# Fifty-two small fp32 tiles in place of two bf16 matmuls in TensorE's warm-up

## Chip, cores and metric

The kernel runs on one core of one Trainium2 chip. The metric is the device time of one execution in microseconds (us). TensorE (PE), its weight loads (PEld), VectorE (DVE), ScalarE (ACT), GpSimd (POOL) and the DMA queues work at the same time and wait for each other by semaphores.

## What is computed

A deformable 3x3 convolution (dilation 2, two offset groups) on a group-normalised image, a causal attention and a top-2 mixture of eight experts, each added to its input:

```python
x = x + _L0_conv_ref(_gn(x), L0_conv_offset_w, L0_conv_offset_b, L0_conv_weight)   # x: 8 x 32 x 16 x 16
t = _to_tokens(x)
t = t + _L1_attn_ref(_ln_t(t), L1_attn_Wq, L1_attn_Wk, L1_attn_Wv)
t = t + _L1_ffn_ref(_ln_t(t), L1_ffn_router_w, L1_ffn_router_b, L1_ffn_expert_w, L1_ffn_expert_b)
x = _from_tokens(t, x)
```

The first step of the deformable convolution is an ordinary grouped convolution that gives, for each of the nine taps, two offsets and a mask (`om` in the reference). Everything after it needs these.

## The kernel before

The batch is cut into T = 2 halves of four images; four images with 32 channels fill the 128 partitions, and weights are block-diagonal over the four images. Tokens of an image are cut in two halves, so there are four token blocks `a`.

Each engine has one instruction stream, written out by hand, and takes it strictly in that order; semaphores tie the streams together. What matters here is the beginning of these streams.

- DVE zeroes the tile `zerob` (128 x 512 bf16, line 638), takes the statistics of the group norm (lines 642 to 644, with the power of -0.5 on POOL, line 353), and writes two of the three shifted copies of the normalised image into `XS`, a part of the tile `conv_in` (line 653). ACT writes the third (line 447).
- PE waits only for `zerob` and then runs `keep_warm(7, 10)` (line 896): ten bf16 matmuls of 128x128 weights on 512 columns, all of them zeros, into bank 7 of PSUM, which nobody reads. Behind them stand six calls of `offset_conv` (line 906) for the token blocks 0 and 1, three fp32 matmuls of 216 columns each. Then come transposes of the image rows (line 923) into banks 4 and 5, the convolution's first third for block 2, transposes of the sampling columns (line 952) and the broadcasts over partitions (line 970).
- DVE, after an expansion of the image rows into `XR` (line 657, a part of the tile `S`), adds the bias to the convolution of block 0 (line 666) and makes the sampling weights of it (lines 674 to 684), then the same for block 1. POOL does a part for each block (lines 371 to 377) and then expands the second half of the rows (line 384).
- PE's transposes at line 952 wait for these weights of both blocks. From there on PE samples the image (line 1002), with broadcasts (line 970) in between, applies the convolution's taps (line 1012), and goes on to attention (lines 1100 to 1140) and experts (lines 1165 to 1203).

In the trace an fp32 matmul leaves two weight loads and two MATMUL records, a bf16 one leaves one of each. So the 18 matmuls of the first six `offset_conv` calls are 36 records.

The warm-up in the code:

```python
def keep_warm(at, n):
    for _ in range(n):
        mm(bank(at), zerob[:, 0:P], zerob[:], start=True, stop=True)
```

Of the kernel before, what the change touches and what calls it, by code (L numbers as in the profile page):

```python
# [1 line left out]

# [1 line left out]

# [2 lines left out]

F32 = mybir.dt.float32  # L20
# [5 lines left out]

P = 128
# [26 lines left out]


# [8 lines left out]


def shape_constants():

    c = np.zeros((P, NCONST), np.float32)
    p = np.arange(P)

    def put(name, a):
        lo, hi = CONST[name]
        c[:a.shape[0], lo:hi] = a.reshape(a.shape[0], -1)

    put("ident", np.eye(P))
    put("bgmask", (p[:, None] // CG == np.arange(BG)[None]).astype(np.float32))
    put("bmask", (p[:, None] // C == np.arange(B4)[None]).astype(np.float32))
    put("negx", -(p % W)[:, None])
    k = np.arange(KK)
    gx = (p % W)[:, None] + 2 * (k % KS)[None] - PAD  # L80
    put("gridx", np.repeat(gx[:, :, None], BG, 2))
    gy = (np.arange(HALVES)[None, :, None] * (H // HALVES) + (p // W)[:, None, None]
          + 2 * (k // KS)[None, None] - PAD)
    put("gridy", np.repeat(gy[..., None], BG, 3))
    put("rows", np.tile(np.arange(H), (P, 1)))
    sel = np.zeros((PARTS, KG, BG, KG, BG, CG))
    for i in range(KG):
        for j in range(BG):
            sel[:, i, j, i, j, :] = 1
    put("sel", sel.reshape(PROWS, KG * P))  # L90
    put("causal", np.where(p[None, :] > p[:, None], -NEG, 0.0))
    put("rank", np.tile(E - np.arange(E), (P, 1)))
    return c


def hybrid_block(nc, x, offset_w, offset_b, conv_w, attn_w, router_w, router_b, expert_w, expert_b, consts, out):
    with ExitStack() as ctx:
        def sb(name, shape, dt=F32):
            return ctx.enter_context(nc.sbuf_tensor(name, shape, dt))

        def sem(name):
            return ctx.enter_context(nc.semaphore(name))


# [39 lines left out]

        def carve(buf, at, shape):

            n = int(np.prod(shape))
            names = " ".join(f"d{i}" for i in range(len(shape)))
            sizes = {f"d{i}": v for i, v in enumerate(shape)}
            return buf[:, at:at + n].rearrange(f"p ({names}) -> p {names}", **sizes), at + n  # L150


# [4 lines left out]

        GX, _ = carve(conv_in, 0, (KK, HW))
        soft = sb("soft", [P, T, 2 * B4 * SCORES])

# [20 lines left out]

        LG, LG2, eq, oh1, oh2, G, GR = (sb(n, [P, T, NT, E]) for n in ("LG", "LG2", "eq", "oh1", "oh2", "G", "GR"))
        m1, m2, mr, em2, den = (sb(n, [P, T, NT]) for n in ("m1", "m2", "mr", "em2", "den"))

        PS = ctx.enter_context(nc.psum_tensor("PS", [P, 8 * NB], F32))

        def bank(i, n=1):
            return PS[:, i * NB:(i + n) * NB]

        def const(name):  # L190
            return K[:, CONST[name][0]:CONST[name][1]]

        def const_to_cast(name):
            return KCAST[:, CONST[name][0] - NKEEP:CONST[name][1] - NKEEP]


        OMP = bank(0, 4).rearrange("p (a n) -> p a n", a=TH)[:, :, 0:3 * QC]
        FLAG = PS[0:1, 7 * NB:7 * NB + P]

        def ctp(i, n):  # L200

            return bank(i).bitcast(BF16)[0:PROWS, 0:n * 2 * HW].rearrange("p (q k n) -> p q k n", q=n, k=2)


        PART_STEPS = [[(slice(0, 1), 7), (slice(1, 3), 0), (slice(3, 4), 1)]] * T
        NSTEPS = len(PART_STEPS[0])

# [3 lines left out]

# [13 lines left out]

        ident = const("ident")


# [22 lines left out]

        def sems(*names):

            return [[sem(f"{n}{t}") for t in range(T)] for n in names]

# [10 lines left out]

# [3 lines left out]

        NG = KS * HALVES

        GROUPS_BEFORE = ((NG + 4, NG + 2), (T * NG, T * NG))
        Q_ROW = (1, 3, 2)

        def unit_bank(n, q):
            return bank(6 if q == 0 else 4 + (3 * n + q - 1) % 2)[:, 0:UNIT]

        ROW_BANK = (4, 5, 4, 5, 7, 2, 0, 1)

        def s_bank(v, half):

            return bank(v % 2 * 2 + half)[:, 0:HH * KS * W]

        def shifted(t, kx):

            shift = 2 * kx - PAD
            lo, hi = max(0, -shift), W - max(0, shift)  # L290
            src = X[:, t].rearrange("p (h w) -> p h w", h=H)[:, :, lo + shift:hi + shift]
            return src, XS[:, kx, t, PAD:PAD + H, lo:hi]

        def taps(th, q):

            return Q[:, th, q].rearrange("p a k n -> p a (k n)")[:, :, 0:QC]

        def parts_of(th, q):

            return [QP[:, th, q, :, i].rearrange("p a q k n -> p a (q k) n") for i in range(PARTS)] + [  # L300
                v[:, th, q].rearrange("p a q k n -> p a (q k) n") for v in (Q, QR)]

        def per_expert(a):
            return a.unsqueeze(2).broadcast_to([P, NT, E])

        def gates(eng, link, t):

            s = share_step[t]
            link(eng.tensor_tensor(oh2[:, t], oh2[:, t], per_expert(em2[:, t]), ALU.mult), s)
            link(eng.tensor_tensor(oh1[:, t], oh1[:, t], oh2[:, t], ALU.add), s)  # L310
            link(eng.tensor_tensor(G[:, t], oh1[:, t], per_expert(den[:, t]), ALU.mult), gates_ready[t])

            link(eng.tensor_tensor(GR[:, t], G[:, t], per_expert(ls_rstd[:, t]), ALU.mult), s)

        block = ctx.enter_context(nc.Block())


        @block.sync
        def _(sp):
            x_v = x.rearrange("(t b) c h w -> t (b c) (h w)", t=T)  # L320
            for t in range(T):
                sp.dma_start(X[:, t], x_v[t]).then_inc(x_in[t], 16)
            for ky in range(KS):
                taps_k = slice(KS * ky, KS * ky + KS)
                sp.dma_start(OW[:, taps_k], offset_w[:, taps_k]).then_inc(ow_in[ky], 16)
            sp.dma_start(K[:], consts[:, 0:NKEEP]).then_inc(const_in, 16)
            sp.dma_start(OB[:], offset_b).then_inc(ob_in, 16)
            sp.dma_start(KCAST[:], consts[:, NKEEP:]).then_inc(cast_in, 16)
            sp.dma_start(CW[:], conv_w).then_inc(cw_in, 16)
            sp.dma_start(AW[:], attn_w).then_inc(aw_in, 16)  # L330
            sp.dma_start(EW[:], expert_w).then_inc(ew_in, 16)
            sp.dma_start(RW[:], router_w).then_inc(rw_in, 16)
            sp.dma_start(RB[:], router_b).then_inc(rb_in, 16)
            sp.dma_start(EB[:], expert_b).then_inc(eb_in, 16)

            out_v = out.rearrange("(t b) c h w -> t (b c) (h w)", t=T)
            for t in range(T):
                sp.wait_ge(y_ready[t], 1)
                sp.dma_start(out_v[t], Y[:, t]).then_inc(out_done, 16)
            sp.wait_ge(out_done, 16 * T)  # L340


        @block.gpsimd
        def _(pool):
            pool.memset(half_pow[:], -0.5).then_inc(half_ready, 1)

            pool.memset(XS, 0.0).then_inc(xs_pads, 1)
            pool.memset(Q[:].rearrange("p a q k n -> p a q (k n)")[:, :, :, QC:], 0.0).then_inc(q_pads, 1)

# [5 lines left out]

# [4 lines left out]

            def link(ins, s):

                count[s.name] = count.get(s.name, 0) + 1
                ins.then_inc(s, 1)
                pool.wait_ge(s, count[s.name])

            def sample_columns(th):

                pool.wait_ge(om_ready, th.stop)
                n = th.stop - th.start  # L370
                link(pool.tensor_tensor(taps(th, 0), OM[:, th, 1], const("gridx").unsqueeze(1).broadcast_to([P, n, QC]),
                                        ALU.add), q1_step)
                p0, p1, p2, q, r = parts_of(th, slice(0, 1))
                link(pool.tensor_copy(p0, q), q1_step)
                link(pool.tensor_tensor(r, q, p0, ALU.subtract), q1_step)
                link(pool.tensor_copy(p1, r), q1_step)
                pool.tensor_tensor(p2, r, p1, ALU.subtract).then_inc(px_parts[th.start // HALVES], 1)

# [3 lines left out]

# [5 lines left out]


# [16 lines left out]

            pool.memset(VA[:, :, :, C:C + 1], 1.0).then_inc(ones_column, 1)
            pool.memset(LS[:, :, :, C:C + 1], EPS).then_inc(eps_column, 1)

# [3 lines left out]

# [11 lines left out]

# [5 lines left out]
            n = E // 2  # L431
# [4 lines left out]


        @block.scalar
        def _(act):

# [7 lines left out]

# [4 lines left out]

# [3 lines left out]

# [4 lines left out]

            def tents(n):

                act.wait_ge(px_done, n + 1)
                if n >= NTX:
                    act.wait_ge(wxy_ready, 3 * (n - NTX + 1))
                act.activation(TX[:, n % NTX], unit_bank(n, 0), ACT.Abs, bias=const("negx")).then_inc(dist_x, 1)  # L468
                act.wait_ge(dist_x, n + 1)
                act.activation(TX[:, n % NTX], TX[:, n % NTX], ACT.Relu, bias=1.0, scale=-1.0).then_inc(tent_x, 1)  # L470

            def samples_out(v):

# [6 lines left out]

            def general(t):

# [13 lines left out]

# [12 lines left out]

# [5 lines left out]

# [6 lines left out]

# [8 lines left out]

# [4 lines left out]


            def th_of(t):
                return slice(HALVES * t, HALVES * t + HALVES)

# [3 lines left out]

            def qkv_out(t):
                act.wait_ge(qk_done[t], 1)

# [9 lines left out]

            def exps(t, b):

# [5 lines left out]

# [3 lines left out]

            def experts_out(t, b):  # L570

# [3 lines left out]

# [5 lines left out]

# [3 lines left out]

# [3 lines left out]

# [36 lines left out]


# [3 lines left out]

            def link(ins, s):

# [3 lines left out]

            dve.memset(zerob[:], 0.0).then_inc(zero_ready, 1)

# [5 lines left out]

# [8 lines left out]

# [6 lines left out]

            def offsets(a):

# [3 lines left out]


# [7 lines left out]

                link(dve.tensor_tensor(taps(th, 3), taps(th, 2), taps(th, 1), ALU.subtract), q_step)
                link(dve.tensor_tensor(taps(th, 3), taps(th, 3), ME[:, th], ALU.add), q_step)

# [5 lines left out]

# [4 lines left out]

            def weight_tents(n):

# [6 lines left out]

# [4 lines left out]

            def general(t):

# [11 lines left out]

# [24 lines left out]

# [5 lines left out]

            dve.tensor_reduce(dymax[:], OM[:, :, 0, :], AX.XY, ALU.max, apply_absolute_value=True).then_inc(dy_max, 1)  # L750
            weight_tents(3)

# [9 lines left out]


            def th_of(t):
                return slice(HALVES * t, HALVES * t + HALVES)

            def flat(a, t):
                return a[:, th_of(t)].rearrange("p a b c -> p (a b c)")

            def tok(a, t):  # L770
                return a[:, th_of(t)].rearrange("p a b c -> p (a b) c")

            def per_token(a):
                return a.unsqueeze(2).broadcast_to([P, NT, C])

            def conv_tokens(t):

# [3 lines left out]

            def center(t, n):

# [8 lines left out]

            def normalize(t):

# [3 lines left out]

            def maxima(t, b):

# [4 lines left out]

            def attended(t):

# [4 lines left out]

# [6 lines left out]

# [5 lines left out]

            def choose_first(t):

# [6 lines left out]

            def choose_second(t):

                link(dve.tensor_tensor(LG2[:, t], LG2[:, t], per_expert(m2[:, t]), ALU.subtract), gate_step[t])
                first_zero(t, LG2, oh2, chosen)

            def denominators(t):  # L840

                dve.wait_ge(gate_exp[t], 2)
                link(dve.reciprocal(den[:, t], den[:, t]), den_ready[t])

            def mix(b):

# [4 lines left out]

# [34 lines left out]


        @block.tensor
        def _(pe):
            mm = pe.matmul  # L890
            pe.wait_ge(zero_ready, 1)

            def keep_warm(at, n):

                for _ in range(n):
                    mm(bank(at), zerob[:, 0:P], zerob[:], start=True, stop=True)

            def offset_conv(a, ky):

# [10 lines left out]

            def transpose_rows(r):

# [12 lines left out]

# [6 lines left out]

# [4 lines left out]

            def transpose_parts(t, i):

# [15 lines left out]

            def broadcast(n, q):

# [15 lines left out]

            def sample(v, beside, start=0):


# [17 lines left out]

# [12 lines left out]

            def conv_taps(t, half):

# [6 lines left out]

            def general(t):

# [28 lines left out]

            keep_warm(7, 10)
# [14 lines left out]

            def weights(n):

                return [(broadcast, n, q) for q in range(1, NQ)]

# [18 lines left out]


# [7 lines left out]

# [7 lines left out]

# [4 lines left out]

            def scores(t, b):

# [12 lines left out]

# [9 lines left out]

            def weigh_values(t, b):

# [8 lines left out]

# [7 lines left out]

            def experts(t, b):

# [13 lines left out]

# [6 lines left out]

            def add_transposed(t, a, src):

                return mm(YP[t][:, a * P:a * P + P], src.rearrange("p b c -> p (b c)"), ident, start=False, stop=False,
                          skip_group_check=True)

            def open_result(t):

# [8 lines left out]

            def add_bias(t):

# [4 lines left out]

            def sum_experts(a):

# [6 lines left out]

            def close_result():

# [5 lines left out]

# [56 lines left out]


def blocks_on_diagonal(w, n):

# [4 lines left out]


def layouts(a):

    f = np.ascontiguousarray

# [6 lines left out]

    def columns(v):

# [4 lines left out]

# [21 lines left out]


# [10 lines left out]
```

## Time and profile before

| | |
|---|---|
| median of 2 runs | 125.75 us (125.75 to 125.76) |
| span of the profiled execution, first to last instruction | 123.4 us |
| time around the span, against that median | 2.35 us |
| PE busy | 109.4 us, 89% of the span |
| DVE, ACT, POOL busy | 66.8, 50.3, 37.2 us |
| mean granted TensorE clock | 0.961 of full speed |

The profiled execution has no separate time beside its span; the runs agree within 0.01 us, so it is taken as 125.75 us, 2.35 us more than its span. In the rows, `PE` is the matmul side of TensorE and `PEld` its weight loads. A row gives start or window, busy time, engine, line of the kernel, operation, what it writes and reads, and how many records it stands for. The ends of matmuls are modelled and reach a little into the next one, so the distance between starts says more than a single duration. The chain of waits is the work that ended last, followed back from the end.

### The profile page before, as it was taken

The numbers are of one execution on the slowest core, as the hardware profiler recorded it, in microseconds if no ns is written. First come the engines' busy times: TensorE is split into PE (matmuls) and PEld (weight loads), VectorE is DVE, ScalarE is ACT, GpSimd is POOL, SyncE is SP. The second block draws the span as 40 slices with busy tenths as digits, with TensorE's granted clock in tenths as the row PEclk, the third lists the DMA queues.
The fourth block names the chain that finished last, engine by engine and source line by source line (L and its number), as shares of the span: only waits on it lengthen the run. The fifth ranks groups of instructions, "written<-read, shape, count | busy, mean of one in ns | idle before, by whom it ended". The sixth has DMA issues, their size and how long they took to land.

```text
span 123.4 us, 2262 instructions
## 1 busy us (share of the span) xinstructions
PE 109.4 (89%) x842; PEld 96.7 (78%) x843; DVE 66.8 (54%) x153; ACT 50.3 (41%) x112; POOL 37.2 (30%) x69
## 2 busy tenths in 40 slices
PE   6999643799999998999999999999989989999821
PEld 2499532788799897997998989999779988977711
DVE  1858897516345640554551740034706859799980
ACT  4300530705225438756360021991457865412111
POOL 6308393004878800000000410000500040795520
PEclk9999999558999999999999999999999999999995
DMA  4997000000000000000000000000000000000011
GB/s 95 334 372 270 0 0 0 5 0 0 0 0 11 0 0 0 0 5 3 0 5 0 0 8 0 5 0 0 0 0 5 3 0 0 0 0 5 0 43 43
DMA packets 2221, 3.74 MB, mean 30 GB/s; under 512 B 512, under 2 KB 1440, under 8 KB 2208
## 3 DMA queue, kind: packets, MB, share of 16 engines
q1 hardware_dynamic: 2208, 3.57, 8.4%
q8 instruction: 8, 0.13, 0.4%
q14 instruction: 5, 0.04, 0.1%
HBM read 3.30 MB, written 0.26 MB: 29 GB/s over the span
## 4 chain that ended last, share of the span: by engine, by line
PE 62%; DVE 22%; DMA 4%; issue 4%; ACT 3%; SPq 2%; POOL 1%; DVEq 0%
PE PS L1002 21%; PE PS L970 8%; PE PS L1012 7%; PE PS L906 6%; PE PS L1119 5%; DMA K<-consts 4%; DVE QR L682 3%; PE PS L1140 3%; DVE MO L884 2%; PE PS L1131 2%; PE PS L988 2%; DVE oh L824 2%; DVE LG L832 2%; DVE soft L848 2%; PE PS L923 1%
## 5 line engine op out<-in xcount | busy, mean ns | idle before, releaser
L1002 PE MATMUL PS<-WXY,XB 128*128 128x144 f32 (+2 forms) x208 | 35.6, 292 | 0.0
L700 DVE SCALAR_TENSOR_TENSOR WXY<-PS,TX 128x384 f32<-128x384 f32 x36 | 19.1, 555 | 21.6 <-PE PS L970 21.2
L1002 PEld LDWEIGHTS PS<-WXY,XB 128*128 128x128 f32 x208 | 28.2, 190 | 1.6 <-issue 1.6
L412 POOL TENSOR_TENSOR ls_rstd<-ls_var,half_pow 128x8 f32<-128x8 f32 x4 | 6.6, 1658 | 57.5 <-DVE ls_var L791 57.5
L906 PE MATMUL PS<-conv_in 128*128 128x216 f32 x72 | 16.9, 388 | 0.3 <-ACT conv_in L447 0.3
L970 PE MATMUL PS<-CT,selb 120*128 120x128 bf16 x144 | 15.9, 228 | 0.9 <-ACT TX L468 0.8
L906 PEld LDWEIGHTS PS<-conv_in 128*128 128x128 f32 x72 | 14.4, 214 | 1.0 <-DVE conv_in L653 0.8
L970 PEld LDWEIGHTS PS<-CT,selb 120*128 120x128 bf16 x144 | 12.1, 105 | 3.0 <-issue 2.2
L468 ACT ACTIVATE TX<-PS,K 128x384 f32<-128x384 f32 x12 | 6.9, 579 | 10.2 <-PE PS L970 10.0
L477 ACT ACTIVATE S<-PS 128x384 f32<-128x384 f32 x12 | 5.2, 490 | 9.2 <-PE PS L1002 9.2
L803 DVE TENSOR_REDUCE smin<-PS 128x1 f32<-128x128 f32 (+1 forms) x16 | 4.9, 352 | 7.5 <-PE PS L1121 7.4
L1012 PE MATMUL PS<-CW,S 128*128 128x128 f32 x72 | 8.5, 276 | 0.0
L1012 PEld LDWEIGHTS PS<-CW,S 128*128 128x128 f32 x72 | 8.2, 192 | 0.0
L1165 PE MATMUL PS<-EW,LT 128*128 128x256 f32 x32 | 7.7, 384 | 0.0
L1119 PE MATMUL PS<-KT,QT 128*128 128x128 f32 x48 | 7.4, 290 | 0.0
L1140 PEld LDWEIGHTS PS<-VA,soft 128*128 128x128 f32 x48 | 6.0, 191 | 1.4 <-ACT soft L568 1.2
L456 ACT ACTIVATE ME<-OM 128x72 f32<-128x72 f32 x4 | 1.1, 263 | 14.5 <-DVE OM L666 14.5
L1140 PE MATMUL PS<-VA,soft 128*128 128x33 f32 x48 | 6.4, 271 | 0.5 <-ACT soft L568 0.4
L1119 PEld LDWEIGHTS PS<-KT,QT 128*128 128x128 f32 x48 | 6.6, 191 | 0.1
L568 ACT ACTIVATE soft<-PS 128x384 f32<-128x384 f32 x8 | 3.9, 490 | 6.3 <-PE PS L1131 6.2
L470 ACT ACTIVATE TX<-TX 128x384 f32<-128x384 f32 x12 | 6.3, 523 | 0.4
L451 ACT ACTIVATE XB<-PS 128x512 f32<-128x512 f32 x8 | 4.6, 589 | 4.1 <-PE PS L923 4.0
(137 smaller groups left out, 167.4 us busy)
## 6 DMA issues: line engine op xcount, KB each, us to landing
conv_in<-offset_w SPq DMA_DIRECT2D x3, 324.0 KB, 4.1
CW<-conv_w SPq DMA_DIRECT2D x1, 576.0 KB, 6.2
EW<-expert_w SPq DMA_DIRECT2D x1, 512.0 KB, 7.1
KCAST<-consts SPq DMA_DIRECT2D x1, 384.0 KB, 5.3
X<-x SPq DMA_DIRECT2D x2, 128.0 KB, 2.1
out<-Y SPq DMA_DIRECT2D x2, 128.0 KB, 1.7
AW<-attn_w SPq DMA_DIRECT2D x1, 192.0 KB, 6.3
K<-consts SPq DMA_DIRECT2D x1, 190.5 KB, 4.5
```

Source lines behind the costliest of these rows:

```text
L412: pool.tensor_tensor(ls_rstd[:, t], ls_var[:, t], half_pow[:], ALU.pow).then_inc(ln_pow[t], 1)
L468: act.activation(TX[:, n % NTX], unit_bank(n, 0), ACT.Abs, bias=const("negx")).then_inc(dist_x, 1)
L470: act.activation(TX[:, n % NTX], TX[:, n % NTX], ACT.Relu, bias=1.0, scale=-1.0).then_inc(tent_x, 1)
L477: act.activation(S[:, t, KS * ky:KS * ky + KS, half * P:half * P + P].rearrange("p k (h w) -> p k h w", h=HH), s_bank(v, half).rearrange(" ...
L700: dve.scalar_tensor_tensor(WXY[:, v % 3, Q_ROW.index(q), :, half * P:half * P + P], unit_bank(n, q).rearrange("p (k n) -> p k n", k=KS), - ...
L906: ins = mm(OMP[:, a], XS[:, kx, t, row:row + HH].rearrange("p h w -> p (h w)"), OW[:, k], start=k == 0, stop=k == KK - 1)
L970: ins = mm(unit_bank(n, q)[:, kx * P:kx * P + P], selb[:, k % KG], CT[:, q, k // KG, t, half * P:half * P + P], start=True, stop=True)
L1002: ins = mm(s_bank(v, half)[:, (lo - half * HH) * KS * W:(hi - half * HH) * KS * W], XB[:, t, r], w, start=False, stop=False, skip_group_ch ...
L1012: ins = mm(TOK[t][:, half * P:half * P + P], S[:, t, k, half * P:half * P + P], CW[:, k], start=k == 0, stop=k == KK - 1)
L1119: mm(SC[t][b][:, (hq + j) * P:(hq + j + 1) * P], QT[:, t, hq * P:hq * P + P], KT[:, t, b, j * P:j * P + P], start=True, stop=j < hq)
L1140: ins = mm(AOP[t][:, hq * B4 + b], PT[t][:, b, (hq + j) * P:(hq + j + 1) * P], VA[:, HALVES * t + j, b], start=j == 0, stop=j == hq)
L1165: ins = mm(EX[t][b][:, half * E * O:half * E * O + E * O], LT[:, HALVES * t + half], EW[:, b], start=True, stop=True)
```

## The change

PE's warm-up has eight of the bf16 matmuls instead of ten, and behind them 52 fp32 matmuls on the same zeros (the tile read as 128 x 256 fp32), which use a part of the 128x128 array each:

- 12 of 32 rows by 128 columns of the array, on 128 moving columns: three rounds over four tiles that lie one below the other, each with a PSUM bank of its own (4 to 7)
- 8 of the same tiles on 256 moving columns: two rounds over four
- 24 of 32x32, on 144 moving columns: two rounds over twelve (four rows of tiles by three columns of them)
- 8 of 128 rows by 32 columns, on 144 moving columns: two rounds over four side by side, all in bank 4

Each has its own weight load, no wait and no semaphore. Nothing reads what they write. The other engines' streams are the same. Apart from blank lines the whole diff is:

```diff
-            keep_warm(7, 10)
+            zerof = zerob[:].bitcast(F32)
+            def tiled_warm(shape, tiles, n, rounds):
+                k, m = shape
+                for _ in range(rounds):
+                    for i, j in tiles:
+                        mm(bank(4 + i)[m * j:m * j + m, 0:n], zerof[k * i:k * i + k, 0:m], zerof[k * i:k * i + k, 0:n],
+                           start=True, stop=True, skip_group_check=True)
+            keep_warm(7, 8)
+            tiled_warm((32, P), [(i, 0) for i in range(4)], P, 3)
+            tiled_warm((32, P), [(i, 0) for i in range(4)], 2 * P, 2)
+            tiled_warm((32, 32), [(i, j) for j in range(3) for i in range(4)], 144, 2)
+            tiled_warm((P, 32), [(0, j) for j in range(4)], 144, 2)
```

The start of PE's stream before; `zerob` is the warm-up, `conv_in` the offset convolution, and a row counts matmuls as written, not records:

```order
0 L888 UNCONDITIONAL_BRANCH
1 L896 MATMUL PS<-zerob 128x512 x10
2 L906 MATMUL PS<-conv_in 128x216 x18
3 L923 MATMUL PS<-K,S 128x128 x16
4 L906 MATMUL PS<-conv_in 128x216 x3
5 L952 MATMUL PS<-identb,QP 120x128 x16
6 L970 MATMUL PS<-CT,selb 128x128 x12
```

The same place now; line numbers differ since blank lines went, and L726 is what L906 was:

```order
0 L712 UNCONDITIONAL_BRANCH
1 L718 MATMUL PS<-zerob 128x512 x8
2 L856 MATMUL PS<-zerob 128x128 x12
3 L856 MATMUL PS<-zerob 128x256 x8
4 L856 MATMUL PS<-zerob 32x144 x32
5 L726 MATMUL PS<-conv_in 128x216 x18
6 L741 MATMUL PS<-K,S 128x128 x16
7 L726 MATMUL PS<-conv_in 128x216 x3
8 L766 MATMUL PS<-identb,QP 120x128 x16
9 L782 MATMUL PS<-CT,selb 128x128 x12
```

Three groups of rows stand now between the warm-up that stayed and the offset convolution; nothing else changed its place.

## Rows read from the trace of the kernel before

**Rows 1.** The page: busy tenths in 40 slices of the span.

```profile
PE   6999643799999998999999999999989989999821
PEclk9999999558999999999999999999999999999995
```

**Rows 2.** Windows: from:to, length, busy (records) by engine, granted clock, DMA share, GB/s.

```profile
1.19:4.62 3.43, 3.43 (x9) 1.22 (x10) 1.51 (x7) 1.02 (x2) 2.07 (x4) 1.00 0.75 222
5.50:12.31 6.81, 6.81 (x38) 6.77 (x39) 4.71 (x9) 0.80 (x2) 2.96 (x7) 1.00 0.90 324
16.84:20.59 3.75, 0.00 (x0) 0.00 (x0) 3.63 (x3) 0.60 (x1) 2.67 (x1) 1.00 0.00 0
21.69:28.51 6.82, 6.11 (x28) 5.44 (x29) 2.20 (x5) 2.19 (x4) 0.00 (x0) 0.50 0.01 2
28.51:33.00 4.49, 4.49 (x38) 3.78 (x36) 2.17 (x5) 2.36 (x5) 3.15 (x10) 1.00 0.00 0
```

**Rows 3.** Timeline, start to 16 us: the warm-up and what follows it on PE and PEld.

```profile
4.15 0.15 PEld L896 LDWEIGHTS PS<-zerob 128*128 128x128 bf16 x1 [0.28 <-issue]
4.58 0.12 PEld L896 LDWEIGHTS PS<-zerob 128*128 128x128 bf16 x1 [0.28 <-issue]
...
4.82 0.38 PE L896 MATMUL PS<-zerob 128*128 128x512 bf16 x1
5.50 6.81 PE L906 MATMUL PS<-conv_in 128*128 128x216 f32 x36 [0.30 <-ACT conv_in L447]
```

**Rows 4.** Chain of waits, 3 to 22 us: start, us, what.

```profile
3.06 4.47 DMA K<-consts
...
7.62 1.50 DVE S L657
9.12 0.82 issue
9.94 0.38 DVE OM L666
...
12.50 0.42 DVE QR L682
...
13.59 0.39 DVE OM L666
...
16.02 3.76 DVE QR L682
...
20.59 0.88 PE PS L952 x12
```

**Rows 5.** Timeline around 16 us: the two long operations on POOL and DVE.

```profile
15.81 3.70 POOL L384 TENSOR_TENSOR S<-conv_in,K 128x2048 f32<-128x2048 f32 x1
16.02 3.75 DVE L682 TENSOR_TENSOR QR<-Q,QP 128x240 f32<-128x240 f32 x1
```

**Rows 6.** Chain of waits, later: PE stretches whose records stand close together.

```profile
25.79 0.64 PE PS L970 x6
...
28.67 0.34 PE PS L970 x6
...
63.26 4.07 PE PS L1012 x36
...
72.12 0.74 PE PS L1002 x6
...
91.49 0.87 PE PS L1100 x4
```

**Rows 7.** Timeline of PE, 109 to 113 us: matmuls on a part of the array.

```profile
109.83 0.38 PE L1172 MATMUL PS<-K,G 128*32 128x128 f32 x2
110.05 1.89 PE L1165 MATMUL PS<-EW,LT 128*128 128x256 f32 x8
111.87 0.69 PE L1196 MATMUL PS<-GT,EB 32*128 32x256 f32 x2
112.50 0.94 PE L1203 MATMUL PS<-K,soft 128*128 128x128 f32 x6
```

**Rows 8.** Timeline of PE, 23 to 32 us: the same operation at either clock.

```profile
23.32 2.47 PE L906 MATMUL PS<-conv_in 128*128 128x216 f32 x6
...
26.22 2.45 PE L906 MATMUL PS<-conv_in 128*128 128x216 f32 x6
...
28.84 1.31 PE L906 MATMUL PS<-conv_in 128*128 128x216 f32 x6
...
30.33 1.31 PE L906 MATMUL PS<-conv_in 128*128 128x216 f32 x6
```

## Prediction

> **What bounds the kernel now.** I read the slices of the page first. PE is at nine tenths or more in most of them, with a dip in the fifth to seventh slice; the clock row falls to half in the eighth and ninth [rows 1]. So PE sets the time from about 20 us on, and before that something else does. The windows show what: PE is idle from 16.84 to 20.59 us, while DVE is busy for 3.63 of these 3.75 us [rows 2]. The chain of waits then names the path through the beginning: the constants' DMA lands at 7.53 us, DVE expands the rows (line 657), from 9.94 it makes the sampling weights of block 0, from 13.59 those of block 1, and its last long step runs from 16.02 to 19.78; only then can PE go on, at 20.59 [rows 4]. PE's offset convolution is not on that chain. It starts at 5.50, when ACT has written the last shifted copy, and its 36 records take 6.81 us, the first half of them until about 5.50 + 3.41 = 8.9, with the tail of the last record about 9.0 [rows 3]. DVE reads that half at 9.94, since it is still at line 657 [rows 4]. So the convolution has 0.9 us of slack there, and no more. For block 1 there is more: ready at 12.31, read at 13.59.
>
> The warm-up itself lies beside the loads and the group norm. It starts at 1.19, its ninth matmul starts at 4.58 and its tenth at 4.82, and it is over by 5.20; PE then stands until 5.50 [rows 3]. The page has no clock record for the first microseconds and prints full speed there, but the matmuls tell: from 4.15 to 4.58 is 0.43 us for 512 columns, the lower level of 1.2 GHz, and from 4.58 to 4.82 is 0.24 us, the upper one of 2.4 GHz [rows 3]. The eight that stay are the ones that ran at 1.2 GHz, in the same place, so I take the clock to rise at the same moment as before, just as they end. What is added then runs at 2.4 GHz.
>
> **The change part by part.** *Removed:* the two matmuls at 4.58 and 4.82. They lie wholly before 5.50, and PE waits there for ACT. On the path this gives nothing; it makes room for 5.50 - 4.58 = 0.92 us of other work.
>
> *Added:* 52 fp32 matmuls, 104 records, before the convolution on an engine that takes matmuls in order. No row shows several tiles of the array in turn, so I bound their time from the nearest rows [rows 6]. A record of 128 fp32 columns stands 4.07 / 36 = 0.113 us behind the one before, one of 144 columns 0.74 / 6 = 0.123 us, one of 256 columns 0.87 / 4 = 0.218 us, each on the whole array. One after the other:
>
> - 12 matmuls of 128 columns: 24 x 0.113 = 2.71 us
> - 8 of 256 columns: 16 x 0.218 = 3.49 us
> - 32 of 144 columns: 64 x 0.123 = 7.87 us
> - sum 14.1 us
>
> That is the upper end. The lower end has the tiles of one round all beside each other, so that a round costs one matmul: 3 x 0.226 + 2 x 0.436 + (2 + 2) x 0.246 = 2.5 us. Between them stands what the trace shows of PE's fastest pace with a weight load for each record: 0.34 / 6 = 0.057 us in the broadcasts of line 970 [rows 6], which for 104 records makes 5.9 us. A further reason from the rows sets the middle: a matmul on one tile has two records, and on a 32x128 tile too the second follows the first, 0.63 us for both from 111.87 to 112.50 [rows 7]. If the first record of a tile may run beside the second of the tile before, but not ahead of it, each matmul costs one record: half of 14.1, 7.0 us. I take that, as it lies nearest to the 5.9 us of the pace that a row does show, and keep 2.5 and 14.1 as the ends.
>
> *Change of tile shape:* the 32x128 matmul of line 1196 took 0.63 us up to the next one on the whole array, where two records of 256 columns take 2 x 0.218 = 0.44 [rows 6, 7]: 0.19 us more for going to a part of the array and back. The 128x32 pair of line 1172 took 110.05 - 109.83 = 0.22 us, the price of two 128-column records, so it shows no such cost [rows 7]. I count 0.19 us for three changes of shape (to 32x128, to 32x32, to 128x32) and nothing for the last: 0.6 us.
>
> *Sum:* the added stretch is 7.0 + 0.6 = 7.6 us and ends at 4.58 + 7.6 = 12.2. The convolution starts at 12.2 instead of 5.50, 6.7 us later. Of these 0.9 is the slack before DVE's read at 9.94; the rest, 5.8 us, is on the path. DVE's work for block 0 then starts the moment the convolution is done, and block 1 follows 3.65 us behind it as now (13.59 - 9.94), with its convolution done by then. From there nothing that I can find takes the delay back: no DMA is left to wait for (its share of time is 0.01 or less in the later windows), ACT and POOL follow the same convolution, and from 20.59 on PE has no idle stretch of that size [rows 1, 2]. One thing could: DVE's line 682 took 3.76 us for block 1 and 0.42 for block 0 [rows 4], because POOL's line 384 ran beside it for 3.70 us [rows 5]. Both follow the same convolution by the same steps, so I expect the pair to meet again; were they to miss each other, up to 3.3 us would come back. Forecast: 125.75 (the span of 123.4 and 2.35 around it, the median too) + 5.8 = 131.6 us.
>
> **What the Trainium skill says to it.** The rows above show only one tile at a time. The Trainium skill (TensorEngine Tiling (Array Packing), Key Properties) states that tiles work independently and that different tiles can load weights and multiply in parallel. Taken alone, that is the 2.5 us end, a rival below. The Trainium skill (TensorE: Matmul & The Clock Gate, What overlaps and what doesn't) adds that matmuls start and end strictly in program order; with two records for each fp32 matmul that speaks for the 7.0 us. No run here shows either yet.
>
> **Rivals.**
> 1. *The tiles of a round run fully beside each other.* The place is the 104 records, the price 2.5 us, with changes of shape 3.1. The convolution then starts at 4.58 + 3.1 = 7.7, 2.2 us late, of which 0.9 is slack: 127.0 us, within 2%. It decides if the whole stretch is under 0.92 + 0.9 + 2.5 = 4.3 us. For it: four tiles of a round have their own rows and banks. Against it: two records for each matmul, and 5.9 us at the pace that line 970 shows.
> 2. *No overlap at all.* 14.1 + 0.6 us puts the convolution at 19.3, 13.8 late, 12.9 on the path: 138.6 us. For it: in all rows shown a record follows the end of the one before. Against it: none of these is on another tile than its neighbour.
> 3. *The clock falls in or behind the stretch.* It fell before when PE had stood idle from 16.84 to 20.59, and stayed at 0.50 from 21.69 to 28.51 [rows 2]; six records of the convolution took 2.47 us there and 1.31 at full clock [rows 8]. If small tiles were taken for idleness, the second half of the stretch would take 3.8 us more and half of the convolution 3.4 more: 138.8 us. Against it: PE is never without work in it.
> 4. *The later fall of the clock goes.* The idle stretch moves by 5.8 us, and whether the clock falls after it again is open. The 12 slow records of line 906 cost 2.47 + 2.45 - 2 x 1.31 = 2.3 us, and the 15 or so broadcasts beside them, at 0.64 us for six against 0.34 [rows 6], 0.8: without the fall 3.1 us less, 128.5 us. Against it: the idle stretch is as long as before.
>
> **How the numbers follow.** The forecast has 0.55, rival 1 0.12, rival 2 0.15, rival 3 0.10, rival 4 0.08. About 2% (2.5 us) is what a measurement of this kernel can tell from no change. Slower by more than that are the forecast, rivals 2 and 3 and most of rival 4: 0.85. Within 2% are rival 1, but for the part of it that meets rival 4, and a little of rival 4: 0.13. Faster needs rival 1 and rival 4 at once: 0.02. The range goes from just above rival 1, 127.5, to rival 3, 138.8; the forecast's own is 130 to 133.
>
> **What would show it.** Right: the records on `zerob` in the profile after start at 1.19 and end near 12.2; their spacing, averaged over 104, is about 0.07 us; DVE's line 666 follows the convolution's first half at once; the idle stretch of PE before line 952's twelve records is again about 3.75 us, shifted by some 6 us. Wrong: a stretch that is over by 9 us (rival 1) or lasts to 19 (rival 2), a granted clock of 0.50 before the convolution ends (rival 3), or a row of 0.42 us for the second pass of line 682.

## The result, and the profile after

| | before | changed |
|---|---|---|
| median of 2 runs each | 125.75 us | 128.59 us (128.11 and 129.07) |
| ratio, 95% interval | | 1.0231 (1.017 to 1.0291) |
| span of the profiled execution | 123.4 us | 127.1 us (its time 129.07) |
| mean granted clock | 0.961 | 0.955 |

The change costs 2.8 us. (Three profiles further down, of runs 2, 5 and 10, were taken in executions that were over 1.5% above the fastest of the same kernel; what is read from one of them is said of that execution only.) I had forecast 5.8 and a range that began at 127.5, so the direction and the range held, the range by luck, as the part on the prediction shows. The size was half of what I said, and the reason lies in the term on which the sum rested, the length of the added stretch.

The page of the changed kernel, busy tenths in 40 slices [rows 1]:

```profile
PE   6999981589999999899999999999989989999921
PEclk9999999657999999999999999999999995899998
```

The dip in the clock row after the seventh slice is still there, and the 34th and 35th slices are new: a second fall, which the first profile of before does not have.

The timeline of PE in the changed kernel, up to 16 us [rows 3]:

```profile
1.19 3.60 PE L718 MATMUL PS<-zerob 128*128 128x512 bf16 x8 [1.19 <-DVE zerob L509]
4.71 4.16 PE L856 MATMUL PS<-zerob 32*128 32x128 f32 x104
8.80 6.84 PE L726 MATMUL PS<-conv_in 128*128 128x216 f32 x36
```

The 104 records take 4.1 us, from 4.71 to 8.80, not 7.6. The convolution starts 3.3 us later than at 5.50, not 6.7. What stands beside what is seen in a narrow cut of the same timeline, 4.71 to 4.75 us:

```profile
4.71 0.60 PE L856 MATMUL PS<-zerob 32*128 32x128 f32 x4
```

Four records start within 0.04 us: the four tiles of a round start together, though each has a second record to come. (That they belong to four tiles follows from run 4, where all records go to one tile and only one starts in the same 0.04 us.)

The chain of waits of the changed kernel, start to 24 us [rows 4]:

```profile
1.19 3.60 PE PS L718 x8
4.78 4.09 PE PS L856 x104
8.87 6.77 PE PS L726 x36
...
18.40 3.65 DVE QP L543
...
23.30 1.39 PE PS L766 x12
```

The beginning of the chain is now PE itself: the constants' DMA and DVE's expansion of the rows are gone from it, and warm-up, tiles and convolution stand in their place. PE's transposes that stood at 20.59 [rows 4] start at 23.30, 2.7 us later.

DVE and POOL in the changed kernel's timeline [rows 4, 5]:

```profile
12.49 0.38 DVE L532 TENSOR_TENSOR OM<-PS,OB 128x216 f32<-128x216 f32 x1 [2.36 <-PE PS L726]
...
18.23 3.66 POOL L297 TENSOR_TENSOR S<-conv_in,K 128x2048 f32<-128x2048 f32 x1
18.40 3.64 DVE L543 CAST QP<-Q 128x240 bf16<-128x240 f32 x1
```

DVE now sits idle for 2.36 us and is released by PE; its first read of the convolution is at 12.49 in place of 9.94, 2.55 us later. The long operation of DVE beside POOL's is there again, 3.64 us, one instruction earlier in DVE's order.

Windows of the changed kernel [rows 2]:

```profile
4.71:6.43 1.72, 1.72 (x29) 1.72 (x32) 1.61 (x8) 1.04 (x2) 0.69 (x1) 1.00 0.99 346
6.43:8.80 2.37, 2.37 (x80) 1.53 (x76) 1.19 (x2) 0.11 (x1) 0.29 (x1) 1.00 1.06 378
...
23.49:30.32 6.83, 6.07 (x38) 5.48 (x37) 2.60 (x5) 2.21 (x4) 0.00 (x0) 0.50 0.00 0
105.41:108.83 3.42, 3.42 (x9) 2.14 (x9) 3.11 (x10) 1.47 (x4) 0.48 (x1) 0.50 0.00 0
```

The trace's record of the clock begins at 6.43 here, where it began at 4.62 before; what stands ahead of the first record is printed as 1.00. So the first 1.72 us of the stretch ran at 1.2 GHz, as the 29 records in it against 80 in the next 2.37 us also say, and half of that, 0.86 us, is what the late rise cost. The second fall, 105.41 to 108.83, lies in the experts. How much each part gives can be followed at PE's and ACT's milestones: PE's last record of the scores (line 1119, now 924) starts at 99.82 after 97.08, 2.7 us later; ACT's last copy at 124.61 after 120.88, 3.7 later. So 2.7 us of the profiled execution's longer span come from the beginning and 1.0 from the second fall, between these two executions. (The time grew by 3.3, not 3.7: 2.0 us lie around this span, and I had put 2.35 around that of before. In 39 later runs of the kernel before it is 1.75 to 1.86, so the profiled one probably took some 125.2 us.)

### The profile page after: what moved, and what is told of

It reads as the page before. It is cut to its first block, busy times and chain, and to the rows that moved or that the text cites. A ratio compares the mean times of both kernels' runs of the same rounds, so it can differ in the third digit from the quotient of the medians.

```text
span 127.1 us, 2467 instructions
## 1 busy us (share of the span) xinstructions
PE 114.7 (90%) x945; PEld 100.6 (79%) x945; DVE 67.4 (53%) x153; ACT 50.2 (40%) x112; POOL 37.7 (30%) x69
## 4 chain that ended last, share of the span: by engine, by line
PE 75%; DVE 17%; ACT 4%; issue 2%; POOL 0%; DVEq 0%
PE PS L810 21%; PE PS L726 11%; PE PS L782 8%; PE PS L818 7%; PE PS L924 4%; PE PS L942 3%; PE PS L856 3%; PE PS L964 3%; DVE QP L543 3%; PE PS L718 3%; DVE MO L710 2%; PE PS L797 2%; DVE oh L659 2%; PE PS L741 2%; PE PS L766 2%
## 5 line engine op out<-in xcount | busy, mean ns | idle before, releaser
L726 PE MATMUL PS<-conv_in 128*128 128x216 f32 x72 | 16.1, 375 | 0.0
L726 PEld LDWEIGHTS PS<-conv_in 128*128 128x128 f32 x72 | 14.0, 208 | 0.3 <-issue 0.2
L964 PE MATMUL PS<-EW,LT 128*128 128x256 f32 x32 | 9.1, 434 | 0.0
L964 PEld LDWEIGHTS PS<-EW,LT 128*128 128x128 f32 x32 | 6.5, 213 | 0.9
L766 PE MATMUL PS<-identb,QP 128*120 128x128 bf16 x32 | 3.2, 248 | 3.9 <-DVE QP L546 3.9
```

Source lines behind the costliest of these rows:

```text
L726: ins = mm(OMP[:, a], XS[:, kx, t, row:row + HH].rearrange("p h w -> p (h w)"), OW[:, k], start=k == 0, stop=k == KK - 1)
L766: ins = pe.transpose(ctp(at, q.stop - q.start)[:, j, kg, half * P:half * P + P], QP[:, HALVES * t + half, qj, kg].rearrange("p i n -> p (i ...
L964: ins = mm(EX[t][b][:, half * E * O:half * E * O + E * O], LT[:, HALVES * t + half], EW[:, b], start=True, stop=True)
```

## Experiments

Theory A: what counts is the time for which PE is held ahead of the convolution, beyond the slack; the tiles are short because they run beside each other. Theory B, its rival: the small tiles also keep the clock low, then or later. Diffs are against the changed kernel where nothing else is said. Runs of one batch share a chip with runs of the kernel before, which had medians of 125.67, 125.58 and 125.50 us there, single runs between 124.2 and 126.4.

**1. The changed kernel again.**

> The changed kernel once more, for its interval and for a second profile. Theory A (the stretch on PE ahead of the offset convolution is all that counts, 4.1 us in the first profile) expects 128 to 129 us again, with a spread of up to 1 us that follows the moment at which the granted clock rises: the first profile had it at 6.43 us, 1.8 us later than in the kernel before. Theory B (the small tiles themselves keep the clock low) expects it to rise at 6.4 us or later in this profile too, never near 4.6.

128.57 us against 125.67, ratio 1.0202 (1.0141 to 1.0262), single runs from 127.04 to 130.04. In this profile the clock's record begins at 4.16 us. Groups by form in the window of the stretch (records | busy us, mean ns):

```profile
L856 PE MATMUL PS<-zerob 32*128 32x256 f32 x16 | 1.0, 375 | 0.0
L856 PE MATMUL PS<-zerob 32*32 32x144 f32 x48 | 1.0, 290 | 0.0
L856 PE MATMUL PS<-zerob 32*128 32x128 f32 x24 | 0.9, 287 | 0.0
...
L856 PE MATMUL PS<-zerob 128*32 128x144 f32 x16 | 0.7, 292 | 0.0
```

and its timeline:

```profile
4.47 3.36 PE L856 MATMUL PS<-zerob 32*128 32x128 f32 x104
7.76 6.84 PE L726 MATMUL PS<-conv_in 128*128 128x216 f32 x36
```

At the upper clock throughout, the stretch is 7.76 - 4.47 = 3.3 us. Sixteen records of 256 columns, which at 0.218 us each would be 3.5 us one after the other, take 1.0. Theory B's "never near 4.6" is refuted; the spread that A expected is there, and three times as wide. In two of the six runs 2.7 and 2.9 us lie around the span in place of some 2.0; what lies there no trace shows.

**2. Only the removal.**

> Only the removal: eight bf16 matmuls and no tiles. Both theories expect 125.8 us within 0.5: the two matmuls lay in the time in which PE waits for ACT until 5.50. Against both: a rise of the clock that comes later because PE pauses from 4.6 to 5.5, so that the convolution runs partly at the lower clock, which would cost up to 3 us.

```diff
             keep_warm(7, 8)
-            tiled_warm((32, P), [(i, 0) for i in range(4)], P, 3)
...
-            tiled_warm((P, 32), [(0, j) for j in range(4)], 144, 2)
```

126.08 us, ratio 1.0023 (0.9991 to 1.0055): 0.4 us, within the 0.5 that both theories allowed. The late rise that I named as the case against both does come in single executions: in this profile the clock's record begins at 9.44 us, and DVE, which is done with the rows early, waits for the convolution:

```profile
11.12 0.38 DVE L532 TENSOR_TENSOR OM<-PS,OB 128x216 f32<-128x216 f32 x1 [1.56 <-PE PS L726]
```

That execution took 126.83 us. The median shows little of it.

**3. Plain matmuls of the same length.**

> In place of the 52 tiles 15 more of the bf16 matmuls on the whole array, 0.215 us each at the upper clock, 3.2 us in all, about the time that the tiles would take there. Theory A expects the time of the changed kernel within 0.7 us (128 to 129). Theory B expects it to be faster than that by 1 us or more, with the clock rising at 4.6 us.

```diff
-            keep_warm(7, 8)
-            tiled_warm((32, P), [(i, 0) for i in range(4)], P, 3)
...
-            tiled_warm((P, 32), [(0, j) for j in range(4)], 144, 2)
+            keep_warm(7, 8 + 15)
```

127.57 us, ratio 1.0168 (1.0118 to 1.0218): 1.0 us under the changed kernel by the medians, with intervals that overlap. The profiles are alike, since here too the clock rose early. Timeline of PE:

```profile
1.19 6.76 PE L718 MATMUL PS<-zerob 128*128 128x512 bf16 x23 [1.19 <-DVE zerob L509]
7.78 6.73 PE L726 MATMUL PS<-conv_in 128*128 128x216 f32 x36
```

The convolution starts at 7.78 here and at 7.76 in run 1, and the spans are 125.2 and 125.1 us; both have the second fall, at 103.48 and 103.14. By time alone B's expectation came true (1.0 us less, with the rise at 4.50) and A's did not, by 0.3. But 0.6 of the 1.0 us lie around the spans: the median spans are 126.2 with tiles, 125.8 here and 123.9 before. And where the clock rises early in both, the convolution starts at the same time. So tiles and plain matmuls of the same length cost the same there, which is A's case; whether the other 0.4 us is chance or a clock that rises late more often with tiles, these runs do not show.

**4. All tiles in one corner of the array.**

> The same 52 matmuls with the same sizes, but every tile at the corner of the array, so that no two can run beside each other. Leaves the positions of the zeros aside, the output is the same. Theory A expects the stretch to take the sum that I had as the upper end, 14 us instead of 4.1, and the time to grow by 10 us to about 138.5. If the tiles of the changed kernel did not overlap and were cheap for another reason, the time stays near 128.6.

```diff
-            tiled_warm((32, P), [(i, 0) for i in range(4)], P, 3)
+            tiled_warm((32, P), [(0, 0)] * 4, P, 3)
...
-            tiled_warm((32, 32), [(i, j) for j in range(3) for i in range(4)], 144, 2)
+            tiled_warm((32, 32), [(0, 0)] * 12, 144, 2)
...
```

149.22 us, ratio 1.1885 (1.1826 to 1.1944), twice the growth that A expected. Its timeline of PE, first the cut from 4.71 to 4.75, then the whole:

```profile
4.71 0.50 PE L856 MATMUL PS<-zerob 32*128 32x128 f32 x1
...
4.71 24.55 PE L856 MATMUL PS<-zerob 32*128 32x128 f32 x104
29.20 6.84 PE L726 MATMUL PS<-conv_in 128*128 128x216 f32 x36
```

and its windows:

```profile
4.71:8.42 3.71, 3.71 (x29) 3.62 (x29) 1.89 (x6) 1.13 (x2) 0.53 (x2) 1.00 1.00 344
8.42:28.90 20.48, 20.48 (x77) 14.36 (x76) 1.72 (x1) 0.00 (x0) 1.28 (x1) 0.50 0.16 62
```

One record in 0.04 us in place of four: the overlap hangs on the places of the tiles. After 8.42 there start 12 records of 256 columns and 64 of 144. Until the convolution they take 29.20 - 8.42 = 20.78 us at a granted clock of 0.50; half of that is 10.4, and my sum has 12 x 0.218 + 64 x 0.123 = 10.5 for them. So the upper end of 14.1 us was right for tiles that cannot overlap, and the growth was twice what A expected because the clock fell at 8.42 although PE's row shows it busy all the time. My rival 3 is thus real, not for the changed kernel but for its tiles taken one at a time. Why the clock fell is not shown: no run separates how much of the array a matmul uses from how densely the records follow.

**5. Another order of the tiles.**

> The same 52 matmuls on the same tiles, in another order: all matmuls of one tile one behind the other, then those of the next tile. If PE starts matmuls strictly in the order of the program (A2), a tile's first record waits for the last but one of the tile before, so most of the overlap is lost: a stretch of 9 to 14 us in place of 3.1 to 4.1 and a time of 134 to 139 us, more if the clock falls as it did with all tiles in one corner. If each tile of the array takes its own matmuls as they come (A1), the stretch stays at 3 to 5 us and the time at 128 to 129.

```diff
-            tiled_warm((32, P), [(i, 0) for i in range(4)], P, 3)
+            tiled_warm((32, P), [(i, 0) for i in range(4) for _ in range(3)], P, 1)
...
-            tiled_warm((P, 32), [(0, j) for j in range(4)], 144, 2)
+            tiled_warm((P, 32), [(0, j) for j in range(4) for _ in range(2)], 144, 1)
```

Four runs: 128.53, 129.11, 132.66 and 132.83 us, with a median of 130.88; the ratio of 1.0286 (1.02 to 1.0372) is that of the two lower ones. The profile is of the run of 132.83. Its timeline from 4.71 to 5.32, and windows:

```profile
4.71 1.17 PE L856 MATMUL PS<-zerob 32*128 32x128 f32 x4
...
4.71:13.27 8.56, 8.56 (x106) 6.66 (x105) 3.75 (x7) 1.15 (x2) 2.42 (x3) 1.00 0.84 295
```

The clock's record begins at 13.36, so the whole stretch of 8.6 us ran at 1.2 GHz, which by my estimate is 4.3 us at the upper clock, against 3.3 in the order of the changed kernel. A2 is refuted: all four times lie under its 134. A1's figures hold (4.3 us in its 3 to 5, and 128.53 and 129.11 us for its 128 to 129), but not its picture of tiles that start at once: four records have started by 5.32 us, where the first profile of the changed kernel, at the same clock, has eleven. So in this execution the order cost about 1 us; the times of the two lower runs lie among those of run 1. That the clock stayed low so long with PE fully busy is in line with run 4, but this one profile does not show a cause.

**6. Half of the tiles.**

> One round of each kind, 26 matmuls. By the second profile of the changed kernel (3.1 us of stretch at the upper clock, of which some 0.6 are changes of shape) the stretch takes about 1.8 us and ends near 6.4, 0.9 us after 5.50, which is just the slack that I read before DVE's read at 9.94. The theory that only the time beyond this slack costs anything expects 125.7 us within 0.5, no change; without such slack it would be 126.6 or more.

```diff
-            tiled_warm((32, P), [(i, 0) for i in range(4)], P, 3)
-            tiled_warm((32, P), [(i, 0) for i in range(4)], 2 * P, 2)
+            tiled_warm((32, P), [(i, 0) for i in range(4)], P, 1)
+            tiled_warm((32, P), [(i, 0) for i in range(4)], 2 * P, 1)
...
```

(One round of the other two kinds as well.) 126.35 us, ratio 1.0077 (1.0026 to 1.0127): 0.8 us, between the two expectations. The profile is on the side of the slack. The convolution starts at 6.44, 0.94 late, and DVE expands the rows and then reads it:

```profile
7.82 2.40 DVE L525 TENSOR_TENSOR S<-conv_in,K 128x2048 f32<-128x2048 f32 x1 [1.49 <-DMA K<-consts]
10.14 0.37 DVE L532 TENSOR_TENSOR OM<-PS,OB 128x216 f32<-128x216 f32 x1
```

The read is 0.2 us after 9.94, but the expansion began 0.2 us later too, at 7.82 in place of 7.62, since the constants landed later; from its start to the read it is 2.32 us in both. So all of the 0.94 us is absorbed in this profile. The slack is not fixed: it ends with DVE's expansion, which began anywhere from 7.16 (run 2) to 8.35 (run 5) in the profiles. Where the constants land early, or the clock rises later than the 4.86 of this profile, a part of the 0.94 comes through. That this makes up the 0.8 us of the median is argued, not shown.

**7. Twice the tiles.**

> Twice the rounds of every kind, 104 small matmuls. If tiles of a round overlap and all of the stretch beyond the slack is on the path, the second half costs its full time, 2.5 us at the upper clock (3.1 less 0.6 for changes of shape that do not double): 131 us, up to 133 where the clock rises late. If there were more slack further down, less than 1 us more than the changed kernel's 128.6.

```diff
-            tiled_warm((32, P), [(i, 0) for i in range(4)], P, 3)
+            tiled_warm((32, P), [(i, 0) for i in range(4)], P, 6)
...
-            tiled_warm((P, 32), [(0, j) for j in range(4)], 144, 2)
+            tiled_warm((P, 32), [(0, j) for j in range(4)], 144, 4)
```

131.10 us, ratio 1.0444 (1.0382 to 1.0507), 2.5 us more than the changed kernel, as expected. Timeline of PE:

```profile
4.71 6.16 PE L856 MATMUL PS<-zerob 32*128 32x128 f32 x208
10.81 1.36 PE L726 MATMUL PS<-conv_in 128*128 128x216 f32 x6
```

6.1 us for 208 records and 3.3 for 104. The clock's record begins at 5.09 here, so half of 5.09 - 4.71, 0.2 us, is the clock's: the rounds cost about 2.6 us, and what does not double, the changes of shape, about 0.7. The 2.5 us are nearly all of the 2.6, so there is no further slack down the line. (This profile has 0.57 us without work inside the convolution, from 12.17, for which it shows no wait.) With tiles beside each other the clock held to the end of the stretch:

```profile
5.09:10.81 5.72, 5.72 (x209) 4.78 (x205) 3.48 (x6) 1.00 (x2) 1.83 (x3) 1.00 1.03 379
```

**8. The kernel before, a second profile.**

> The kernel before, unchanged, for a second profile. If the moment at which the clock rises varies from execution to execution whatever the kernel, it differs from 4.62 us here, and no part of the 1.8 us by which it came later in the first profile of the changed kernel is the change's. The convolution still starts at 5.5 and the clock falls once after the idle stretch; a second fall near 103 us, which the three profiles with a long warm-up have, is not expected.

One time, 126.08 us, span 124.3. Windows:

```profile
5.55:6.90 1.35, 1.35 (x5) 1.28 (x5) 0.55 (x2) 0.53 (x1) 0.00 (x0) 1.00 1.06 374
6.90:12.40 5.50, 5.50 (x32) 5.50 (x31) 4.36 (x8) 0.26 (x1) 3.53 (x7) 1.00 0.79 299
20.55:27.38 6.83, 5.93 (x37) 5.33 (x38) 2.46 (x6) 2.21 (x4) 0.00 (x0) 0.50 0.01 2
102.47:105.89 3.42, 3.42 (x10) 2.10 (x8) 3.14 (x9) 1.37 (x4) 0.38 (x1) 0.50 0.00 0
```

The clock rises at 6.90 here: five records in 1.35 us, then 32 in 5.50. The moment varies between executions of one kernel. And the second fall, which I did not expect, is in the kernel before as well.

**9 to 11. Work for PE in its idle stretch.** Two of these in the kernel before, one in the changed one; the line is the same in all but for the number. Nothing reads what the added matmuls write.

```diff
             transpose_parts(0, 0)
+            keep_warm(6, 16)
             transpose_parts(0, 1)
```

> The kernel before with 16 bf16 matmuls on zeros into the free bank 6, put where PE is idle for 3.75 us (16.84 to 20.59), 16 x 0.215 = 3.4 us of work. If the fall of the clock at 21.7 in all profiles follows from that idle stretch, it is gone, and with it what I priced at 3.1 us: 122.6 us. If the clock falls for another reason or the gain is swallowed by DVE and ACT, the time stays at 125.7, and it grows if the filling runs past the moment at which DVE is done.

122.13 us against 125.58, ratio 0.9765 (0.9715 to 0.9815), mean granted clock 0.993. Its timeline of PE and a window behind it:

```profile
16.79 3.40 PE L896 MATMUL PS<-zerob 128*128 128x512 bf16 x15
20.50 0.88 PE L952 MATMUL PS<-identb,QP 128*120 128x128 bf16 x12 [0.31 <-DVE QP L684]
...
22.81 1.31 PE L906 MATMUL PS<-conv_in 128*128 128x216 f32 x6
```

```profile
20.50:27.50 7.00, 6.24 (x61) 5.84 (x62) 4.20 (x9) 3.44 (x8) 1.11 (x4) 1.00 0.00 0
```

The fall is gone, and so is the second one (granted 1.00 from 5.94 to 118.58). Six records of the convolution take 1.31 us there and not 2.47 [rows 8], and the filling, of which the trace has 15 records, ends before DVE does. This version beats both kernels.

> Half of the filling in the kernel before, 8 x 0.215 = 1.7 us in the idle stretch of 3.75 us. If any work that breaks the idleness holds the clock, 122 us as with 16. If the clock looks at how much PE does, it falls in some executions and not in others: a spread from 122 to 126 us.

Eight in place of 16: 124.81 us, single runs of 122.25, 124.33, 125.28 and 126.33, and in the profile the clock is at 0.50 from 21.70 to 28.52 again. The run of 122.25 has a mean granted clock of 0.994, as with 16, the others 0.953 to 0.967: half of the filling held the clock in one execution of four.

> The changed kernel with the same 16 matmuls in PE's later idle stretch. The filling gave 3.45 us in the kernel before (125.58 to 122.13). If what the change costs is only the late start of the convolution, with the clock's later fall a matter by itself, the filling gives the same here, and 124.6 to 125.6 us remain: 2.5 to 3.5 us over the filled kernel before. If the change's cost lay in the clock after the idle stretch, the two filled kernels come within 1 us of each other.

124.11 us against 125.50, ratio 0.9874 (0.9837 to 0.991). The filled changed kernel is 1.98 us over the filled kernel before, which was timed in another batch (its kernel before at 125.58). That is under the 2.5 to 3.5 that I expected of A and over the 1 us of its rival, so neither expectation was met. Timeline of PE, whose clock record begins at 4.77:

```profile
4.71 3.36 PE L856 MATMUL PS<-zerob 32*128 32x128 f32 x104
8.01 6.84 PE L726 MATMUL PS<-conv_in 128*128 128x216 f32 x36
...
22.50 0.88 PE L766 MATMUL PS<-identb,QP 128*120 128x128 bf16 x12 [0.41 <-DVE QP L546]
```

A start at 8.01 is 2.5 us after 5.50; less 0.8 of slack this gives 1.7. The transposes start at 22.50 in place of 20.50 in the filled kernel before, 2.00 us later, and the times differ by 1.98. So with neither fall in the profiles the late start is the whole cost. Of the 2.8 us of the unfilled pair about 2.0 are thereby shown; the other 0.8 go with the clock or lie around the spans, in shares that the runs do not separate.

## Why the prediction was wrong in size

- *The removal.* Right by the median: 0.4 us, with an interval that includes zero (run 2). A rise of the clock as late as in its profile was not in my sum.
- *The length of the added stretch.* This is the step that failed. I set 7.0 us for the records, between bounds of 2.5 and 14.1, because each matmul has two records and I let the next tile start no earlier than the second of them; it also lay close to 5.9 us, the fastest pace of loads and matmuls that a row showed. In the trace the first records of all four tiles start within 0.04 us, and the rounds cost about 2.6 us (run 7). The lower bound of 2.5 was right, and it was my rival 1, with a chance of 0.12; its sign, a stretch that is over by 9 us, is there, with 8.80, though the time is 1.6 us over its 127.0. A pace read from matmuls on the whole array was no guide to several tiles: 3.3 us for 104 records are 0.032 us each, under the 0.057. The Trainium skill (TensorEngine Tiling (Array Packing), Key Properties) states that tiles work independently; the trace agrees, 3.3 us against the 14 that all tiles in one place take by my sum at this clock, which run 4 bears out. The strict order of starts (TensorE: Matmul & The Clock Gate, What overlaps and what doesn't, in the Trainium skill) that I took as support is not what these rows show when it is applied to the two records of an fp32 matmul; the measurement decides.
- *The changes of shape.* 0.6 us forecast, about 0.7 measured as what does not double.
- *The slack of 0.9 us.* Right in place and nearly in size: in the changed kernel DVE read 2.55 us late for a convolution 3.3 late, which is 0.75 of slack, and in run 6 0.94 were absorbed, with the constants 0.2 later. It is no constant of the kernel, as run 6 shows.
- *Nothing downstream takes it back, and DVE's and POOL's long operations meet again.* Right: 2.55 us at DVE's first read, 2.7 at PE's transposes, 2.7 at the scores; twice the tiles cost nearly their full length (run 7).
- *The clock rises when the eight matmuls end.* Wrong as a rule: it rose at 4.62 and 6.90 in two profiles of the kernel before and at 6.43, 4.16 and 4.77 in three with the tiles of the change. Before, the slack hides a late rise, as long as it is not as late as the 9.44 of run 2. In the changed kernel nothing hides it, which may account for much of the spread of 3 us in run 1; only one of its six runs has a profile. Whether tiles make a late rise more frequent is open: over all profiles the record begins at 4.16 to 6.43 and once at 13.36 with tiles (run 5), at 4.50 to 6.90 and once at 9.44 without (run 2).
- *Rival 3, the clock falls in the stretch.* It did not in the three profiles of the changed kernel; it does when the tiles are not beside each other (run 4).
- *Rival 4.* The later fall stayed. Its price was 3.1 us in my sum; run 9 gave 3.45, with the second fall gone too.

In sum: with 3.3 us for the stretch in place of 7.6 my own steps give 125.75 + (4.58 + 3.3 - 5.50) - 0.9 = 127.2 us; 0.9 us of late rise, as in the first profile, makes 128.1. That leaves some 0.5 us up to the medians of 128.59 and 128.57, for which the second fall and what lies around the spans are candidates. So with the right length my sum would have come out below the range that began at 127.5; that the time lies inside it is owed to the clock and to what lies around the spans, neither of which was in the sum, and is luck.

What stays open: whether the longer warm-up makes the second fall more frequent. It stands in all six profiles with a stretch of 3 us or more ahead of the convolution and an idle stretch left as it was, and in one of the five others without a full filling (the kernel before twice, half of the tiles, none, half of the filling). The mean granted clock of every run says more. It is 0.953 to 0.955 in the four profiles with both falls and spans of 124.3 to 127.1 us, and 0.960 to 0.961 in the four with the first alone. Of the 39 later runs of the kernel before, 24 are at 0.954 or lower and 11 at 0.960 or higher; of the eight runs of the changed kernel seven are at 0.953 to 0.955 and one at 0.959. Taken by that sign, the second fall is the rule in both kernels, so it stands in the medians of both and can make up only a small part of the 2.8 us; eight runs do not show that it became more frequent.

## What to carry to other kernels

Here an fp32 matmul on a 32-row or 32-column tile cost little where its neighbours in the program used other tiles, and full price where they used the same one; price a round of tiles as one matmul before anything else. Work put ahead of a chain is free only up to the first wait that it delays, so read that wait's release before adding, in more than one profile if it hangs on a DMA. And where PE waits for another engine for several microseconds, matmuls on zeros in that stretch can pay: 16 of them gave 2.3% here.

## What the runs showed that I had not expected

- PE busy without a break was not enough to keep the clock: with one tile in use at a time it was granted 1.00 from 5.00 to 8.42 us and 0.50 from there to 28.90, while with four and more tiles beside each other it was granted 1.00 from 5.09 to the end of the stretch at 10.81 (runs 4 and 7). The Trainium skill (TensorE: Matmul & The Clock Gate, Why this matters for your kernels) advises to leave no idle gaps between bursts of matmuls; run 9 agrees, and run 4 shows a fall where the trace has no gap.
- The moment of the clock's rise differs between executions of the same kernel by more than 2 us (4.62 and 6.90), and a second fall late in the kernel comes in some executions only.
- The long operation that DVE suffers beside POOL's expansion of the rows hit a different instruction (a cast in place of a subtraction) with the same length, 3.64 and 3.76 us.
